# Squares and normalisation of queries and keys on VectorE instead of on GpSimd

**Trace summary.** One profiled execution on the slowest core, in us unless ns is written; L12 is line 12 of the kernel. 1 busy time (PEld: TensorE's weight loads), 2 busy tenths in 40 slices (PEclk: granted clock), 3 DMA queues, 4 the chain that ended last, 5 costly groups with the idle time before them and its releaser, 6 DMA issues.

```text
span 459.5 us, 15729 instructions
## 1 busy us (share of the span) xinstructions
PE 437.2 (95%) x5708; PEld 363.4 (79%) x5708; DVE 365.9 (80%) x872; ACT 317.4 (69%) x528; POOL 192.4 (42%) x283
## 2 busy tenths in 40 slices
PE   5688999999999999999999999999999999999993
PEld 2366888888888888888888888888888888888782
DVE  6778798887978889797988888797888879667462
ACT  4346677695868678686867768586776958676861
POOL 5725433433544434354533444454334335444120
PEclk9999999999999999999999999999999999999997
DMA  3410203021110202020020202002020201103000
GB/s 84 99 34 1 49 13 59 14 46 27 35 27 11 57 11 46 23 46 23 0 57 11 52 17 46 23 11 46 11 57 11 46 11 34 25 1 59 1 14 12
DMA packets 45243, 14.37 MB, mean 31 GB/s; under 512 B 35328, under 2 KB 45056, under 8 KB 45216
## 3 DMA queue, kind: packets, MB, share of 16 engines
q1 hardware_dynamic: 44512, 13.54, 14.4%
q10 hardware_dynamic: 576, 0.46, 0.3%
q0 software_dynamic: 128, 0.01, 0.1%
HBM read 3.44 MB, written 2.10 MB: 12 GB/s over the span
## 4 chain that ended last, share of the span: by engine, by line
PE 84%; DVE 7%; ACT 4%; POOL 2%; issue 2%; DMA 2%; DVEq 0%; POOLq 0%
PE x L957 15%; PE p_s L1007 8%; PE x L1124 7%; PE x L1156 7%; PE x L1165 7%; PE p_t L1007 6%; PE x L1177 6%; PE p_s L1020 5%; PE x L1020 4%; PE x L1097 4%; PE p_s L992 2%; PE x L1108 2%; PE x L1073 2%; ACT L661 2%; PE x L1116 2%; PE x L1061 2%
## 5 line engine op out<-in xcount | busy, mean ns | idle before, releaser
L466 POOL TENSOR_TENSOR s_sb<-s_sb,causal 128x256 f32<-128x256 f32 x96 | 68.5, 734 | 93.1 <-ACT s_sb L559 92.9
L553 ACT ACTIVATE feat<-arg,f_bias 128x1024 f32<-128x1024 f32 x64 | 73.1, 1147 | 10.3 <-DVE arg L768 9.0
L768 DVE TENSOR_SCALAR arg<-p_s,f_low,f_high 128x1024 f32<-128x1024 f32 x32 | 42.8, 1338 | 13.9 <-PE p_s L992 9.3
L1007 PEld LDWEIGHTS p_s<-feat 64*64 64x64 f32 x1024 | 38.6, 132 | 18.2 <-issue 16.5
L315 POOL TENSOR_TENSOR qk_sq<-qkv 128x512 f32<-128x512 f32 x15 | 15.6, 1040 | 86.2 <-DVE qkv L745 86.2
L1007 PE MATMUL p_s<-feat 64*64 64x256 f32 (+3 forms) x1024 | 49.5, 309 | 0.0
L460 POOL TENSOR_TENSOR s_sb<-s_sb,causal 128x512 f32<-128x512 f32 x30 | 37.6, 1274 | 27.2 <-ACT s_sb L565 27.2
L1007 PE MATMUL p_t<-feat 64*64 64x256 f32 (+3 forms) x1024 | 47.0, 299 | 0.6 <-issue 0.6
L1007 PEld LDWEIGHTS p_t<-feat 64*64 64x64 f32 x1024 | 41.3, 133 | 2.2 <-issue 0.7
L768 DVE TENSOR_SCALAR arg<-p_t,f_low,f_high 128x1024 f32<-128x1024 f32 x32 | 42.7, 1333 | 0.0
L1124 PEld LDWEIGHTS x<-xg,disp 128*128 128x128 f32 x256 | 31.4, 200 | 8.3 <-ACT disp L581 7.4
(11 more groups left out here) (154 smaller groups left out, 1053.2 us busy)
## 6 DMA issues: line engine op xcount, KB each, us to landing
out_dram<-out_sb SPq DMA_DIRECT2D x32, 64.0 KB, 2.1
xin<-in_L_attn_x_dram SPq DMA_DIRECT2D x31, 64.0 KB, 2.3
se_rows<-n_L_ffn_slot_embeds_dram SPq DMA_DIRECT2D x1, 256.0 KB, 3.4
w_f<-in_L_ffn_w_dram SPq DMA_DIRECT2D x1, 256.0 KB, 3.9
w_sb<-in_L_ffn_w_dram SPq DMA_DIRECT2D x1, 256.0 KB, 3.7
stack_t<-stack SPq DMA_TRANSPOSE x16, 4.3
wqkv_f<-in_L_attn_Wqkv_dram ACTq DMA_DIRECT2D x1, 192.0 KB, 4.1
bqkv_bc<-in_L_attn_bqkv_dram ACTq DMA_DIRECT2D x1, 192.0 KB, 6.9
```

Of the source, the lines that this page charges most:

```text
L466: pool.tensor_tensor(v, v, m, ALU.mult).then_inc(mb_ok, 1)
L553: nc.scalar.activation(feat[:, k:k + 2, :], arg[:, k:k + 2, :], ACT.Exp, bias=f_bias[:, 0:1]).then_inc(fe_ok, 1)
L768: nc.vector.tensor_scalar(arg[:, k:k + 2, :], (p_s, p_t)[g % 2][:, :, :], f_low[:, 0:1], f_high[:, 0:1], ALU.max, ALU.min).then_inc(cl_ok, 1)
L1007: mm = nc.tensor.matmul(dst[rows:rows + 64, u, o:o + hi - lo], f[:, T + keys:T + keys + 64], f[:, lo:hi], start=True, stop=True, skip_grou ...
```

**Old kernel.**

| | before |
|---|---|
| time, median of 3 | 460.96 us |
| profiled execution, its time and its span | 461.29 us, 459.5 us |
| TensorE matmul busy | 437.2 us (95%) |
| VectorE busy | 365.9 us (80%) |
| ScalarE busy | 317.4 us (69%) |
| GpSimd busy | 192.4 us (42%) |
| granted TensorE clock, mean | 0.994 |
| chain that ended last | PE 84%, DVE 7%, ACT 4%, POOL 2%, issue 2%, DMA 2% |
| square of 128x512 | GpSimd 1.04 us (15 times), VectorE 0.693 us (once, for the first row) |
| normalisation of 128x512 | GpSimd 1.08 us (15 times), VectorE 0.946 us (once, for the first row) |

**Reference program.**

```python
xn = layernorm(x)                       # 16 x 256 x 128, fp32
q, k, v = split(xn @ Wqkv + bqkv)       # 16 heads of 8
# per head and token, for q and for k:
t = t / max(norm(t), 1e-12)             # the norm is over the 8 channels of a head
arg = clip(t @ omega * sqrt(2 s) - s, -20, 20)
f = exp(arg) / sqrt(32) * sqrt(weight)  # 64 features per head
attn = causal_linear_attention(qf, kf, v) @ Wout + bout
xr = rms_norm(xn, gamma_x); se = rms_norm(slot_embeds, gamma_slot)
logits = xr @ se.T                      # 512 slots
dispatch = softmax over the experts; combine = softmax over all slots
slots = dispatch.T @ xr
out = x + attn + combine @ (gelu(slots @ w1) @ w2)
```

**Modification.** For rows 1 to 15 the square moves from GpSimd to VectorE, behind `slots_low` and ahead of the copy of scores 0 (`evac_a(b, 0)`), and the normalisation moves from GpSimd to VectorE, behind the Newton step. In the first pass `qkv_bias` also comes one place earlier, ahead of `evac_a(b, 0)`. For the first row both were on VectorE before, and `stack_low` stays on GpSimd. The functions take the engine as their argument and are unchanged.

```diff
@@ -498,11 +498,9 @@
                     mask_pair(bp, 7)
                 if nxt:
                     residual(b1)
-                    squares(pool, b1)
                 mask_b(b, 0)
                 mask_b(b, 1)
                 if nxt:
-                    qk_apply(pool, b1)
                     stack_low(pool, b1)
                 mask_b(b, 2)
                 mask_b(b, 3)
@@ -913,14 +911,16 @@
                 slots_low(b)
                 if first:
                     xt_low(b1)
+                    qkv_bias(b1)
+                if nxt:
+                    squares(dve, b1)
                 evac_a(b, 0)
-                if first:
-                    qkv_bias(b1)
                 if nxt:
                     qk_norms(b1)
                 evac_a(b, 1)
                 if nxt:
                     qk_newton(b1)
+                    qk_apply(dve, b1)
                 if nxt2:
                     ln_newton(b2)
                 evac_a(b, 2)
```

**Outcome.** New time over old: 0.9963, so close to no change.

The kernel after the change takes 458.58 us (median of 6 runs, 458.16 to 459.49), the kernel before beside it 460.94 us (460.37 to 461.02). The medians lie 2.4 us apart, and the forecast was 459.6 us. The ratio estimated from the same runs is 0.9963 with a 95% interval of 0.9946 to 0.998, which is a gain of 1.7 us (0.9 to 2.5 us).

What follows compares the result with a forecast made beforehand. The prediction took TensorE, 95% busy, as the bound, with one tight spot at the product with w2. About 0.1 us gained there in each of 15 rows, 1.5 us, gave 459.6 us, range 457.8 to 463.5 us.

Steps and rivals of the forecast that it cites:

- The clamp's 0.68 us is a wait for GpSimd's masks: Clamp behind the sum of squares: with the masks over by about 222.6 it costs about 0.15 us instead of 0.68 us.
- The sum starts 0.36 us later, the clamp ends 0.2 us earlier: VectorE's chain before Gelu: sum of squares begins at about 222.15 instead of 221.77, clamp ends near 223.0 instead of 223.17.
- About 0.1 us in each of 15 rows, 1.5 us: TensorE's product with w2: it gains what it waited there, about 0.1 us per row, 1.5 us over 15 rows.
- The idle time of 1.5 us for ScalarE: Ahead of the product with w2: TensorE idles 1.5 us over the run, so an earlier chain gives back 1.5 to 2 us.
- A gain of 1.4 us in the median: Whole kernel: predicted 459.6 us; chances 0.5 faster by over 0.2%, 0.27 within 0.2%, 0.23 slower by over 0.2%.
- 1.64 us of work comes to VectorE per row and about 1.4 us of stretching goes: VectorE per row: added square and normalisation nearly balanced by shorter waits at the clamp and the four-column operation.
- the 0.95 us: Normalisation moved to VectorE: it adds up to 0.95 us there per row.
- The way to slower, 466 us, if the clamp's 0.68 us were its own: Clamp costs 0.68 us itself or masks still overlap: Gelu 0.36 us later in 15 rows, near 466 us; slower by over 0.2%: 0.23.

**Why the prediction was right, and where its sizes were off.**

The main cause of the 2.4 us is a collision of VectorE with GpSimd that the change removes. VectorE clamps the sums of squares of queries and keys, 64 per partition. This clamp took 0.68 us before and takes 0.20 us after, because GpSimd's multiplications of the scores by the causal mask no longer run over it. Logarithm, exponential, table load and Gelu on ScalarE stand behind the clamp, and TensorE's product with w2 behind Gelu. Four runs show it. With GpSimd keeping square and normalisation, and only its second mask waiting for the clamp, the kernel took 457.87 us against 460.33 us, the full gain with no work moved. With the kernel after the change and only the masks held back so that they lay over the clamp, it took 464.79 us, and the clamp took 0.66 us and ended 0.05 us behind the masks. With the square moved to VectorE alone, it took 458.82 us, and with the normalisation moved alone 461.16 us, both against 461.02 us of the kernel before.

The Trainium skill, "SBUF — State Buffer", section "SBUF: two separate sides", says that VectorE and GpSimd take turns at a shared pair of SBUF ports, that the one that comes second is blocked for the whole instruction, and that this holds for VectorE's two-port modes and for its operations with two SBUF inputs against a GpSimd operation that reads SBUF. The trace agrees: the clamp and the two-input operations on `small` were stretched to the end of GpSimd's operation, even at 4 columns (0.16 to 1.03 us). Its section "Who interferes with whom" says that `tensor_reduce` never contends on trn2. Here too the traces agree: the sum of squares (a `tensor_reduce`) took 0.69 us in the kernel before, with masks running over the whole of it, and 0.69 us with the same work and the masks moved away from it.

Point by point:

- *The clamp's 0.68 us is a wait for GpSimd's masks.* This reading was right, as the runs above show.
- *The sum starts 0.36 us later, the clamp ends 0.2 us earlier.* The signs were right. The forecast put square (0.69 us) and score copy (0.55 us) behind 221.07 and the sum at 222.15. The two durations add up to 222.31; 222.15 comes out only if each operation starts some 0.08 us before the record of the one ahead ends, as the trace has it there, and is 0.38 us later than 221.77. From the square's start to the sum's 1.11 us were measured, where this takes 1.08 us. Counted from TensorE's transposes of the slots, which mark the row, the sum starts at 3.71 us instead of 3.30 us, 0.41 us later, and the clamp ends at 4.61 us instead of 4.70 us, only 0.09 us earlier. In every second row the clamp ended only 0.01 us earlier (4.69 us). The square, with two SBUF inputs, met the end of the first mask there and took 0.80 us instead of 0.69 us; in the rows between it took 0.72 us. The prediction took no cost for this meeting.
- *About 0.1 us in each of 15 rows, 1.5 us.* The size of a middle row was too high and that of the first too low. The first row gave 0.52 us, since TensorE waits 1.5 us for Gelu there and every step of the chain counts in full: Gelu starts 0.53 us earlier. Its clamp ran 0.48 us shorter with the sum no later than before. The other 14 gave 0.92 us together, 0.066 us each. That the sum of 1.44 us is so close to 1.5 us is luck, as the two errors cancel. The idle time of 1.5 us for ScalarE from which I argued is the first row's, and it stood unchanged after.
- *A gain of 1.4 us in the median.* Measured were 2.4 us. The rows of the trace that the change touches carry 1.44 us, and the ratio estimated from all runs puts the gain at 1.7 us (0.9 to 2.5 us). In these two profiles the rest, 1.6 us of 3.0 us of span, lies ahead of the first row's mark or behind the last row's. Over eight profiles of related kernels the first mark fell between 30.2 and 32.05 us and the stretch behind the last mark took 29.7 to 30.5 us, with the same work in each. So I can't say how much of the remaining 1 us between medians is the change's.
- *1.64 us of work comes to VectorE per row and about 1.4 us of stretching goes.* Its busy time grew 4.0 us, which is 0.27 us per row for the expected 0.24 us. The normalisation took 0.69 us and not 0.95 us; the 0.95 us were the first row's, where a copy on GpSimd still had 0.40 us to run when it started. The layernorm's scaling gave some back: its mean went from 783 to 928 ns, without a cost on the path. The 0.87 us saved at the four-column operation of the layernorm's Newton step, in the row of the timeline, were worth nothing in time, as the run with the normalisation moved alone shows.
- *The way to slower, 466 us, if the clamp's 0.68 us were its own.* The clamp takes 0.20 us when GpSimd runs nothing over it. The price was near, a little high: with the masks laid over the clamp again Gelu started 0.34 us later than in the kernel before, where the forecast had 0.36 us, the 14 middle rows took 4.5 us longer, and the kernel took 464.8 us.

**What to carry to other kernels.**

When a small VectorE operation takes several times what its size asks, look at what GpSimd runs at that moment: if both end together, the operation waited, and its true price is that of the same line where GpSimd is idle. Before moving work between the two engines, try the order of GpSimd's queue, as one wait of GpSimd between its two masks was worth the whole change here (457.87 us against 460.33 us). But check every VectorE operation under the new place that has two inputs in SBUF or is, as the clamp here, a `tensor_scalar`: with the masks moved off the clamp but onto the layernorm's Newton step the kernel lost 2.3 us (463.31 us against 461.02 us), as TensorE then waited for VectorE at the product that gives the logits. And look for the gain in the start times of the engine that limits, not only in its idle time: of the 0.92 us that the change gave in the 14 middle rows, the idle time recorded ahead of the product with w2 shows 0.37 us.

**What the runs showed of the hardware that I had not expected.**

- What a VectorE operation of these kinds loses to GpSimd follows how much of GpSimd's operation is still ahead when it starts, and not its own size. With 0.17 us left of the mask the 128x512 square took 0.03 us longer (0.72 us for 0.69 us), with 0.25 us left 0.11 us longer (0.80 us). With 0.63 us left the 128x64 clamp took 0.48 us longer (0.68 us for 0.20 us) and a 128x4 operation of the Newton step 0.50 us longer (0.66 us for 0.16 us), and with 1.02 us left of GpSimd's normalisation a 128x4 operation took 0.88 us longer (1.03 us for 0.15 us). In each case the loss is some 0.14 us less than what was left.
- The granted clock in the first row is not the same from run to run. In the profile of the kernel with the normalisation alone moved it was half (1.2 GHz) for 3.4 us there, and that row took 29.29 us. In the kernel before, whose orders up to there are the same and whose TensorE waited the same 1.5 us for Gelu, it did not fall, and the row took 27.82 us.
- A fall ahead of the first mark did not go with a later mark. The profile of the kernel after has 10.2 us at half clock there and its first mark at 30.86 us, that of the kernel before has none and its first mark at 32.05 us. What delayed the latter is open.
